# Second-half shared expert moved behind the expert blocks, one first-half block kept for last, norms done two tiles at a time, GpSimd held until the choice of experts

### Which function is being tuned?

```python
x = x + tanh(g_xattn) * attention(layernorm(x), ctx, Wq, Wk, Wv, Wo)   # 16 heads, 64 context rows per batch, 4 batches
xt = layernorm(x)
probs = softmax(xt @ gate_w.T)                    # 4 experts, the 2 best are taken
y = 0
for e in range(4):
    y += combine[:, e] * (silu(xt @ w1[e].T) * (xt @ w3[e].T)) @ w2[e].T     # hidden width 512
y += (silu(xt @ sw1.T) * (xt @ sw3.T)) @ sw2.T                               # shared expert, hidden width 256
x = x + tanh(g_ffn) * y
```

### What was edited?

- The shared expert of the second half goes behind the last block. The second half of the attention's result is stored to the output at once; after the second-to-last scatter in order it is read back, the shared expert's result is added, and it is stored again.
- One of the five blocks that need the first half alone is kept for last (`LIST`), so the routing of the second half is needed after 4 blocks in place of 5 (`SECOND`). The fifth and sixth block in order have their tokens' lists, gathers and turns at new places.
- The second norm, its transposes and the gate's logits are done for two tiles at a time; the choice of the first half's tokens comes earlier in VectorE's order, and is interleaved.
- GpSimd waits for the choice (`sel_ok`) before its last weight split, and takes over the weights' arithmetic (`weigh`) from VectorE.
- The expert weights are split in another order (`WORDER`), with high and low part of one tile side by side.

```diff
@@ -38,8 +38,13 @@
 MASKED = 1e30
 HALVES = [(0, 4), (4, 8)]
 GROUPS = [(0, 4), (4, 8)]
+NPAIR = NT // 2
+NF = 4
+WORDER = [0, 1, 2, 3, 4, 5, 6, 13, 14, 7, 8, 9, 15, 16, 17, 10, 11, 12]
 
 FIRST = (2 * 4 * P - NE * (P - 1) + P - 1) // P
+SECOND = FIRST - 1
+LIST = [*range(SECOND), *range(FIRST, NBLK), SECOND]
 
...
+
+            sp.wait_ge(base_st, 16 * (NF + 1))
+            sp.wait_ge(y_add, 16 * (NBLK - 1))
+            for h in range(2):
+                t = NF + 2 * h
+                sp.dma_start(x_sb[:, t * D:(t + 2) * D].rearrange("p (t d) -> p t d", d=D),
+                             out[t * P:(t + 2) * P, :].rearrange("(t p) d -> p t d", p=P)).then_inc(back_ld[h], 16)
+            for n in range(NF, NT):
+                sp.wait_ge(xf_ok, n + 1)
+                sp.dma_start(out[cols(n), :], xtile(n)).then_inc(last_st, 16)
             sp.wait_ge(y_add, 16 * NBLK)
+            sp.wait_ge(last_st, 16 * (NT - NF))
...
             def shared_up(u, mat):
 
                 hf, j = divmod(u, JS)
                 t = slice(hf * 4 * P, (hf + 1) * 4 * P)
-                pe.wait_ge(x2_lo, 4 * hf + 4)
-                wait(pe, s_gate, u - 1)
+                pe.wait_ge(x2_lo, 2 * hf + 2)
+                if u >= JS:
...
-            def shared_down(n):
-
-                hf = n // 4
-                pe.wait_ge(s_lo, JS * (hf + 1))
-                wait(pe, xf_ok, n - 1)
-                if n == 0:
+            def shared_down(n, j):
+
+                hf = n // NF
+                if n == 0 and j == 0:
+                    pe.wait_ge(s_lo, JS)
                     pe.wait_ge(settled, 1)
-                if n == 1:
...
+                if n == 3 and j == 0:
+                    pe.wait_ge(lg_rd, NPAIR)
+                if n == NF and j == 0:
+                    pe.wait_ge(s_lo, JS + 1)
+                    pe.wait_ge(g_lo, NBLK)
+                    pe.wait_ge(h_lo, NBLK)
+                    pe.wait_ge(y_ok, NBLK)
+                if n in (NF, NF + 2) and j == 1:
+                    pe.wait_ge(s_lo, JS + 2 + (n - NF) // 2)
+                mm = split3(pe, sd_ps[n], sT[hf][:, 0, j, cols(n % NF)], sT[hf][:, 1, j, cols(n % NF)],
+                            w_hi[:, j, UPC:FFC], w_lo[:, j, UPC:FFC], j == 0, j == JS - 1)
+                if j == JS - 1:
+                    mm.then_inc(s_dn, 1)
...
-            pe.wait_ge(xt_lo, 4)
-            turn_x2(0)
 
             pe.wait_ge(gwlo_ok, 1)
             for n in range(2, 5):
                 scores(n + 3)
                 attend_and_turn(n)
-                turn_x2(n - 1)
+                if n % 2 == 0:
+                    turn_x2(n // 2 - 1)
 
             attend_and_turn(5)
             attend(6, 0)
-            turn_x2(4)
             turn_p(7, 0)
             attend(6, 1)
             turn_p(7, 1)
-            gate_logits(4)
             attend(7, 0)
-            turn_x2(5)
+            turn_x2(2)
+            places(0)
             attend(7, 1)
 
             pe.wait_ge(wf_lo, JS)
             pe.wait_ge(x1_ok, NT - 1)
             shared_up(0, 0)
-            places(0)
             shared_up(0, 1)
-            gate_logits(5)
-            turn_x2(6)
-            pe.wait_ge(pt_lo, 2 * NT)
+            token_table(0)
             shared_up(1, 0)
-            turn_x2(7)
             shared_up(1, 1)
-            gate_logits(6)
-            shared_up(2, 0)
-            shared_up(2, 1)
-            gate_logits(7)
-            shared_down(0)
-            shared_down(1)
-            token_table(0)
-            shared_up(3, 0)
-            shared_up(3, 1)
-            shared_down(2)
-            shared_down(3)
+            gate_logits(2)
+            turn_x2(3)
+            for n in range(2):
+                shared_down(n, 0)
+                shared_down(n, 1)
+            gate_logits(3)
+            for n in range(2, NF):
+                shared_down(n, 0)
+                shared_down(n, 1)
             e = [expert_of(0)]
-            shared_down(4)
-            shared_down(5)
-            shared_down(6)
             turn_block(0)
-            shared_down(7)
             pe.wait_ge(wf_lo, NM)
 
             for i in range(NBLK):
-                if i + 1 < NBLK:
+                if i + 1 < NBLK and i + 1 != SECOND:
                     turn_block(i + 1)
                 if i == 1:
-                    pe.wait_ge(xf_ok, NT)
+                    pe.wait_ge(xf_ok, NF)
                 if i == 2:
                     token_table(1)
                 up_block(i, e[i], lambda: turn_hidden(i - 1) if i > 0 else None)
                 if i == 0:
                     places(1)
+                if i == 1:
+                    weight_table(0)
+                if i + 1 == SECOND:
+                    turn_block(SECOND)
                 if i + 1 < NBLK:
                     e.append(expert_of(i + 1))
-                if i == 1:
-                    weight_table(0)
                 if i > 0:
                     down_block(i - 1, e[i - 1])
-                if i == 5:
+                if i == SECOND:
                     weight_table(1)
             turn_hidden(NBLK - 1)
+            shared_up(2, 0)
...
+            shared_up(2, 1)
+            shared_up(3, 0)
+            shared_up(3, 1)
+            for j in range(JS):
+                for n in range(NF, NT):
+                    shared_down(n, j)
...
             def out_block(i, c):
 
                 act.wait_ge(y_ps, i + 1)
-                if i in (0, FIRST):
+                if i in (0, SECOND):
                     act.wait_ge(wgt_ok, 1 if i == 0 else 2)
                 wait(act, y_add, 16 * (i - 3))
                 act.activation(y_blk[:, i % 4, :], y_acc, ACT.Copy,
-                               scale=(wgt_first if i < FIRST else wgt_tab)[:, bass.ds(c, 1)]).then_inc(y_ok, 1)
+                               scale=(wgt_first if i < SECOND else wgt_tab)[:, bass.ds(c, 1)]).then_inc(y_ok, 1)
...
+            split_w(17)
+            split_x2(2)
             raise_e(0)
             act.activation(warm[:, :], mhalf[:, 0:1], ACT.Silu)
-            normal_x2(6)
             shared_silu(0)
-            split_w(15)
-            split_w(16)
-            normal_x2(7)
-            split_x2(6)
+            shared_silu(1)
+            c = [tokens_of(0)]
             shared_split(0)
-            split_x2(7)
-            shared_silu(1)
-            split_w(17)
+            normal_x2(3)
             shared_split(1)
-            shared_silu(2)
-            c = [tokens_of(0)]
-            shared_split(2)
-            shared_silu(3)
-            c.append(tokens_of(1))
-            shared_split(3)
-            for i in range(2, FIRST - 1):
+            for i in range(1, SECOND):
                 c.append(tokens_of(i))
+            split_x2(3)
+            split_block(0)
             raise_e(1)
-            split_block(0)
-            c.append(tokens_of(FIRST - 1))
+            act.activation(warm[:, :], mhalf[:, 0:1], ACT.Silu)
 
             for i in range(NBLK):
-                if i + 1 < NBLK:
+                if i + 1 < NBLK and i + 1 != SECOND:
                     split_block(i + 1)
                 if i > 0:
                     split_hidden(i - 1)
-                if i == 0:
-                    act.activation(warm[:, :], mhalf[:, 0:1], ACT.Silu)
-                if i > 1 and i + FIRST - 1 - (i == 2) < NBLK:
-                    c.append(tokens_of(i + FIRST - 1 - (i == 2)))
+                if i == SECOND - 1:
+                    c.append(tokens_of(SECOND))
+                if i >= SECOND and i + 3 < NBLK:
+                    c.append(tokens_of(i + 3))
                 silu_block(i)
+                if i + 1 == SECOND:
+                    split_block(SECOND)
+                    c.append(tokens_of(SECOND + 1))
+                    c.append(tokens_of(SECOND + 2))
                 if i > 0:
                     out_block(i - 1, c[i - 1])
-                if i == 2:
-                    c.append(tokens_of(FIRST + 1))
             split_hidden(NBLK - 1)
+            shared_silu(2)
             out_block(NBLK - 1, c[NBLK - 1])
+            shared_split(2)
+            shared_silu(3)
+            shared_split_half(0)
+            shared_split_half(1)
...
+            shared_gate(2)
+            shared_split(2)
+            shared_gate_half(0)
+            shared_gate_half(1)
+            shared_split_half(0)
+            shared_split_half(1)
+            for n in range(NF, NT):
+                add_shared(n)
...
+            def weigh(h):
+                t0, t1 = GROUPS[h]
+                a, z = t0 * NE, t1 * NE
+                n, k = z - a, h * 3
+                pool.wait_ge(lrcp_ok, h + 1)
...
+                pool.wait_ge(route, h * 9 + 9)
+                pool.tensor_tensor(selw[:, a:z, :, :], hit[:, a:z, :].unsqueeze(2).to_broadcast([P, n, 3, NJ]),
+                                   val[:, a:z, 2:5].unsqueeze(3).to_broadcast([P, n, 3, NJ]), ALU.mult).then_inc(selw_ok, 1)
...
             pool.wait_ge(wpart, 3)
-            split_w(14)
```

(231 more changed lines are left out.)

386 lines of the change are left out of this document (204 added, 182 removed).

### What does the profiler show before the change?

How to read it: one execution, slowest core, us unless ns; L and a number is a source line. 1 busy time by engine, 2 the same in 40 slices (tenths; PEclk the granted TensorE clock), 3 DMA queues, 4 the chain that set the end, 5 groups by cost and what they waited for, 6 DMA issues and landing times.

```text
span 235.6 us, 4551 instructions
## 1 busy us (share of the span) xinstructions
PE 217.5 (92%) x1474; PEld 186.9 (79%) x1474; DVE 149.8 (64%) x333; ACT 117.7 (50%) x233; POOL 122.8 (52%) x112
## 2 busy tenths in 40 slices
PE   3999999999999999999877999999999999999930
PEld 2787777788899999997766888888988898888920
DVE  2499998999978989798976693463333343343310
ACT  3577777736847566687133524433344434443220
POOL 3233322563799999989445004654645564463222
PEclk9999999999999999999998899999999999999995
DMA  6975354022223345350024102222432244322311
GB/s 206 321 254 199 113 141 153 0 67 70 67 89 100 127 156 159 90 175 29 0 83 154 56 0 47 45 46 47 64 73 46 47 57 65 59 45 27 42 23 22
DMA packets 12916, 20.97 MB, mean 89 GB/s; under 512 B 2048, under 2 KB 7808, under 8 KB 12896
## 3 DMA queue, kind: packets, MB, share of 16 engines
q1 hardware_dynamic: 9248, 15.71, 20.6%
q0 software_dynamic: 3648, 4.98, 13.4%
HBM read 16.10 MB, written 4.59 MB: 88 GB/s over the span
## 4 chain that ended last, share of the span: by engine, by line
PE 77%; DVE 11%; DMA 3%; issue 2%; ACT 2%; POOL 2%; POOLq 1%; ACTq 0%; SPq 0%; DVEq 0%
PE bankQ L245 7%; PE bankQ L247 7%; PE bankQ L246 7%; PE bankR L378 6%; PE bankP L245 6%; PE bankS L245 6%; PE bankP L247 6%; PE bankP L246 6%; PE bankS L247 6%; PE bankS L246 6%; PE bankR L564 3%; PE bankR L416 2%; PE bankP L349 2%; PE bankS L534 2%; DMA out_dram<-probs,tok 2%
## 5 line engine op out<-in xcount | busy, mean ns | idle before, releaser
L1444 POOL DMA_INDIRECT out_dram<-probs,tok x19 | 30.4, 1600 | 52.2 <-ACT probs L819 38.9
L1426 POOL TENSOR_TENSOR reg<-raw,reg 128x768 fp32r<-128x768 f32 x16 | 30.9, 1938 | 3.6 <-ACT reg L768 3.2
L1435 POOL DMA_INDIRECT probs<-x2d,tok x19 | 20.3, 1068 | 13.6 <-ACT tok L810 9.0
L245 PE MATMUL bankS<-reg,hT 128*128 x76 | 21.6, 284 | 1.8 <-DVE hT L1223 1.8
L1223 DVE TENSOR_TENSOR hT<-bankR,hT 128x512 fp32r<-128x512 f32 x19 | 13.1, 690 | 15.1 <-ACT hT L803 15.1
L819 ACT ACTIVATE probs<-bankS,wgt_tab 128x256 f32<-128x256 f32 x14 | 6.6, 474 | 32.2 <-DMA out_dram<-probs,tok 18.3
L246 PE MATMUL bankS<-reg,hT 128*128 x76 | 21.5, 283 | 0.0
L247 PE MATMUL bankS<-reg,hT 128*128 x76 | 21.5, 283 | 0.0
L1214 DVE TENSOR_TENSOR gT_lo<-bankS,gT_hi 128x256 fp32r<-128x256 f32 x19 | 8.0, 422 | 20.7 <-ACT gT_hi L789 20.7
L1394 POOL TENSOR_TENSOR w_lo<-raw,w_hi 128x512 fp32r<-128x512 f32 (+1 forms) x8 | 9.7, 1216 | 19.2 <-ACT w_hi L691 16.3
L245 PE MATMUL bankP<-reg,gT_hi 128*128 x40 | 17.8, 445 | 0.0
(11 more groups left out here) (266 smaller groups left out, 677.9 us busy)
## 6 DMA issues: line engine op xcount, KB each, us to landing
raw<-ffn_dram SPq DMA_DIRECT2D x18, 384.0 KB, 3.2
raw<-kvq_dram SPq DMA_DIRECT2D x6, 384.0 KB, 4.8
probs<-wo_dram SPq DMA_DIRECT2D x8, 256.0 KB, 2.7
x_sb<-x_dram SPq DMA_DIRECT2D x1, 1024.0 KB, 8.1
x2d<-xn SPq DMA_DIRECT2D x8, 128.0 KB, 1.7
out_dram<-x_sb SPq DMA_DIRECT2D x8, 128.0 KB, 1.8
raw<-kvq_dram SPq DMA_DIRECT2D x2, 256.0 KB, 3.5
probs<-x2d,tok POOLq DMA_INDIRECT x19, 2.9
```

The lines of the kernel that those rows point to most:

```text
L245: eng.matmul(acc, l_hi, r_hi, start=start, stop=False, **kw)
L1426: pool.tensor_tensor(lo, raw[:, m % RS, :], hi.bitcast(F32), ALU.subtract).then_inc(wf_lo, 1)
L1435: pool.indirect_dma_start(out=x_blk[:, i % 4, :], out_offset=None, in_=x2d[:, :], in_offset=bass.IndirectOffsetOnAxis(ap=tok[:, i:i + 1], ...
L1444: pool.indirect_dma_start(out=out[:, :], out_offset=bass.IndirectOffsetOnAxis(ap=tok[:, i:i + 1], axis=0), in_=y_blk[:, i % 4, :], in_offs ...
```

### What were the times without the change?

| | us |
|---|---|
| median of 3 runs | 235.51 |
| lowest and highest run | 235.31, 237.93 |
| the profiled execution's own time | 237.34 |
| its span in the profile | 235.6 |
| TensorE matmul busy | 217.5 (92%) |
| VectorE busy | 149.8 (64%) |
| GpSimd busy | 122.8 (52%) |
| ScalarE busy | 117.7 (50%) |
| mean granted TensorE clock | 0.982 of full speed |

### Faster or slower?

Slower: a run takes 3.5% more time than it did.

The changed kernel takes 245.41 us (242.91 to 245.63, 4 runs); the kernel before, timed beside it, 236.5 us (235.31 to 237.93, 4 runs). The ratio is 1.035 with a 95% interval of 1.025 to 1.045: slower, outside the forecast range of 228.5 to 236.0 us. The profiled run took 245.58 us and has a span of 243.8 us at a mean granted clock of 0.956. Ratios leave out runs over 1.5% above the fastest of the same kernel; that matters for the first experiment alone, of whose four runs two count.

What follows compares the result with a forecast made beforehand. TensorE was taken to be full in the blocks, so starting them earlier moves the end directly. 235.5 - 9.5 + 4 + 2.7 = 232.7 us, set at 232.2 for partial overlap, range 228.5 to 236.0.

Steps and rivals of the forecast that it cites:

- the shared expert's stretch: Before the blocks, from 113 to 130 us: 8.3 us of products leave and 1 to 2 idle return, 9.5 less.
- two late turns: In the blocks, turns of the fifth and sixth block each wait about 2 us for late lists and gathers: 4 more.
- the end: After the last up product: down products, moved 8.3 us, an eviction chain and a store make about 16 us, 2.7 more.
- overlap: In the blocks, the two waits may partly overlap with other work, taking the sum from 232.7 to 232.2 us.
- the 2.9 us of the transfer: In the blocks: time a gather takes to land, after the fifth block's list comes only inside the fourth.
- a clock of 0.84: TensorE's granted clock in the last 6 us of the 113 to 130 us stretch, as read before the change.
- the 1 to 2 us of idle time: From 113 to 130 us: part of TensorE's 3.9 us idle returns, with an earlier choice and gathers waiting less.
- the reading back: At the end: reading the stored second half back hides behind the products, adding nothing unless the scatters are held.
- The scatters: Slower case, near 241 us: weights on GpSimd and late gathers hold them, delaying the end; slower by over 2% 0.07.

Runs made afterwards that it cites:

- the first experiment: The changed kernel with ScalarE reading the token lists of the fifth to seventh block two blocks earlier; 241.99 us, ratio 1.015 to the kernel before.

### Why was the prediction wrong?

The prediction was 232.2 us with a range of 228.5 to 236.0; the kernel takes 245.4 us, 3.5% slower than before. It added -9.5 us in the shared expert's stretch, +4 for two late turns in the blocks and +2.7 at the end, -2.8 in all, and took another 0.5 off for overlap. The spans of the two traces give -6.25, +8.5 and +2.2, and +3.7 in the attention, for which the sum had no term: +8.2 in all. So one term was too small, and two losses, the half clock and the attention, had none.

**Main cause: the token lists of the fifth and sixth block are read too late and one after the other, and TensorE falls to half clock, before the blocks and again inside them.** With the lists read two blocks earlier, the sixth block's gather ahead of the second scatter, and idle products (which nothing reads) that keep the clock full before the blocks, the kernel took 235.2 us in place of 245.4, 10.2 us less. With the clock kept full by idle products alone it took 240.9 us. So about 4.5 us are the half clock, and 5.75 us the lists and gathers by themselves: between these two kernels only the stretch from the fourth to the sixth block differs by more than 0.1 us, 16.9 against 11.2 us. The split is good to about 1 us, since the kernel before took 235.6 us beside the kernel with idle products alone, and 236.5 and 236.4 beside the other two.

**The two late turns (forecast: 2 us each, 4 in all, partly hidden).** This is the mis-sized step. TensorE did wait 2.6 and 1.6 us for the two gathers, about what was forecast, but their cost was more: 5.7 us at a full clock, and with the half clock the changed kernel needs 18.3 us from the fourth to the sixth block, the kernel before 9.7. The second wait is as short as 1.6 us because the products ahead of it ran at half clock; with idle products in its place it was 2.5 us. The list of the fifth block was complete by about 141.8 us, but ScalarE, which works in order, read it at 145.7, inside the fourth block, because it stands there in its program; it reads the sixth's only after it has copied the fifth's turned rows, at 150.8. Each read is followed by a gather of about 2.8 us. So the two waits follow one another and don't overlap. The prediction knew that the fifth block's list comes inside the fourth, but it worked out the waits from the 2.9 us of the transfer, without the chain of reads ahead of it, and then took some off for overlap.

**The half clock (no term).** In the changed kernel TensorE worked 1.79 of 4 us from 114 to 118 us, and then ran at 0.50 for 9 us; after the hole in the blocks the clock fell again. The prediction read a clock of 0.84 in the stretch that it shortened, but counted nothing for the clock of what was left. The Trainium skill (TensorE: Matmul & The Clock Gate, section "Part 1: The HAM clock gate") says that the throttled state is the default and that activity releases it. The trace agrees: work that nothing reads, put into the same waits, held the clock at 1.00 throughout. Why the clock falls at one set of short waits and not at another stays open: in a kernel with the norms of tiles 0 to 3 done singly, and no idle products, the clock stayed at 1.00 from 116 to 124 us with waits of up to 1.05 us and TensorE busy for 5.31 of 8 us.

**The shared expert's stretch (forecast: 9.5 us less).** The size comes out at a full clock: from the shared expert's first product to the first block's, 25.8 us before, and 16.9 us in both kernels with idle products, 8.9 less. Its parts do not: the 1 to 2 us of idle time that were expected back did not come (4.3 us before; 2.2 us and nine idle products, about 2.1, in place of it), and the last 1.4 us of the 25.8 were at half clock, which a full clock shortens. In the changed kernel itself the stretch is 19.6 us, since about its second half runs at half clock.

**The attention part (no term).** The shared expert starts at 107.3 us in place of 103.6, because TensorE is idle for 7.4 us before it in place of 3.9. The paired norms make it wait for two tiles' norms (1.1 us at the first pair) and hold an eviction behind them on ScalarE (1.4 us). Single tiles did not bring this back: in two orders the shared expert started at 108.3 and 107.7 us, with other waits. Whether the pairs, the earlier choice or the weight splits' order cost these 3.7 us stays open. With the lists and the clock put right, the 235.2 us are still 3.0 over the forecast; that they lie inside its range is no confirmation of it, since this loss is in them.

**The end (forecast: 2.7 us more).** Right: from the last block's first product to the end it is 2.2 us more, and the reading back stays hidden. The scatters, which the prediction named as the way to a slower kernel, are not what happened: the sixth to the last block take 63.0 us with the lists late or early, against 63.8 before with a weight table of 0.9 us among them.

With the lists and the clock put right, the restructuring is worth 0.6% (0.2 to 1.0%), because the attention part and the end take back most of what the shared expert's move brings.

### What carries over to other kernels?

When a change wants a later item's data sooner, follow the item's whole chain on the in-order engines (list ready, list read, gather, landing, turn), not the transfer alone: a read that stands behind work which itself waits makes waits follow one another. Where a change takes work away from a stretch of dependent steps, look at the granted clock of what is left: here 9 us ran at half clock, and idle products in the waits, which lengthen nothing as long as the waits stay longer, brought back 4.5 us. And test a wait by moving the read that causes it, with the clock held full, or two losses are mixed in one number: with tiles normed singly the time fell by the expected 2.8 us only because the half clock had moved.

### What was not expected of the hardware?

- TensorE went to half clock without any single long wait: between 114 and 118 us its waits were 1.1 us at most, its busy time 1.79 of 4 us. With nine idle products of 512 columns in that stretch the clock was 1.00 there.
- Steps of VectorE on 16 to 64 elements per partition, which take 0.2 us where GpSimd pauses, took 1.4 to 1.8 us while GpSimd ran weight splits of 1.8 us each, and each ended with a split (at 101.28, 103.00 and 104.77 us, the splits at 101.20, 102.96 and 104.74). The Trainium skill (GPSIMD Engine Reference, section "8. Key points") says that GpSimd shares its SBUF interfaces with VectorE and that they contend in some VectorE forms; the trace agrees for the first of these steps, which reads two SBUF inputs, and the form of the other two isn't shown. A reduction between them took 0.22 us all the same. So the changed kernel's pause of GpSimd during the choice does what it was put in for; in the kernel whose order brought three splits beside the choice, TensorE waited 1.8 and 2.1 us behind it.
